# Two graph layers on one core: own messages' degree and bias at ScalarE, v's bias through Wo once, one clear for a set of semaphores, a score buffer of its own for the last unit

## Chip, cores and metric

One core of one Trainium2 chip. The metric is the device time of one execution in microseconds; of several runs the median. Engines are written PE (TensorE), DVE (VectorE), ACT (ScalarE), POOL (GpSimd) and SP (SyncE, which issues the DMAs).

## What is computed

Eight batches of 1024 nodes with 256 features go through two residual layers over one adjacency matrix: masked attention with 8 heads of 32, then a message layer.

```python
h = jnp.maximum(_layernorm(x, axis=-1), 0.0)
q = split_heads(h @ Wq.T + bq); k = ...; v = split_heads(h @ Wv.T + bv)
scores = jnp.where(adj == 0, -inf, einsum('bhqd,bhkd->bhqk', q, k) * scale)
out = einsum('bhqk,bhkd->bhqd', softmax(scores), v)
x = x + (out @ Wo.T + bo)
h = jnp.maximum(_layernorm(x, axis=-1), 0.0)
mi = einsum('bkd,od->bko', h, Wi); mj = einsum('bkd,od->bko', h, Wj)
deg = a.sum(axis=1)
x = x + deg[None, :, None] * (mi + b) + einsum('ij,bjo->bio', a, mj)
```

The rows of a softmax add up to one, so a bias on v adds `bv @ Wo.T` to every row of `out @ Wo.T`.

## The kernel before

The program is a row of rounds on every engine: SETUP (weights, adjacency, q, k, v of batch 0), FIRST (batch 0), MIDDLE[1] and MIDDLE[0] in a loop of three turns (batches 1 to 6), LAST (batch 7), REST (what is left of batch 7). A round with attention has 64 steps; a step is a unit, one head by 128 queries. In step s, PE makes the scores of unit s (L629, `s_ps`, two buffers), transposes six eighths of unit s-2's exponentials (L640) and multiplies them by v (L662, L668); DVE adds the mask and takes the row maximum (L979), copies part of the transposes of unit s-2 (L986) and casts the last quarter of unit s-1's exponentials to 16 bits (L995); ACT copies the other part (L834) and takes the exponentials (L828); POOL makes the low 16-bit half of that quarter (L1167), which a transposing DMA of SP then turns. A masked row lies in one of three buffers of `probs`, by `buffer(u)`: u mod 3, but the last unit, 63, uses buffer 1, so it waits until unit 61 has been read, and the next round's unit 1 waits until 63 has been.

Side pieces share the PSUM bank `side_ps`, one each one or two steps: q, k, v of the next batch (kinds q, k, v), the output product (o), the messages of a tile of 128 nodes (m) and the neighbour sums (a). Two tables by hand, FRONT (turning of h, q, k, v of four pairs of tiles) and TAIL (o, turning, and the two m), set the step of each. A round does the pairs 0 and 1 of its own batch's tail and the pairs 2 and 3 of the batch before. Each engine runs its list in order; only semaphores tie them.

After a v piece ACT copies it from PSUM (L875), POOL adds the bias, two instructions (L1147), and for the last pair splits it in two 16-bit halves (L1152, L1154). After an m piece ACT copies 512 columns (L901); DVE and POOL split the neighbour half; POOL makes `deg * (mi + b)` of the own half with a sum, a product and a sum (L412, L414, L417). In REST, DVE does these.

Semaphores come in two sets, one per round parity. In step 24 POOL waits that all semaphores of the round before have reached their totals, clears each with an instruction of its own, and lets the other engines go on at the round's end:

```python
pool.wait_ge(s_arrive, 4)
for name, value in reached.items():
    pool.wait_ge(semaphores[name], value)
for name in reached:
    pool.sem_clear(semaphores[name])
```

SP loads the next batch's k and q for heads 0 to 3 in steps 57 to 60, those for heads 4 to 7 in steps 0 to 3.

## Time and profile before

| | us |
|---|---|
| median of 3 runs | 1470.85 (1464.4 to 1473.36) |
| the profiled execution, its own time | 1470.2 |
| span of its trace | 1468.4 |
| PE busy | 1287.6 |
| DVE busy | 1190.0 |
| ACT busy | 1087.7 |
| POOL busy | 912.7 |

The span runs from the first to the last instruction; 1.8 us of the execution lie around it. A busy share is a mean over stages with different limits, so it does not say what a stage waits for: 64 steps of a batch take some 174 us, 2.7 us each, and which engine ends last changes from step to step.

### The profile page before, as it was taken

Reading aid. Unit: us, or ns where it says so; the run is one execution under the profiler, and the core shown is the slowest. Engines: PE = TensorE matmul, PEld = TensorE weight load, DVE = VectorE, ACT = ScalarE, POOL = GpSimd, SP = SyncE. Lnnn points to the kernel's source line nnn. Section 1 sums busy time; section 2 is a strip of 40 time slices with the busy share of each in tenths; the row PEclk is TensorE's granted clock in tenths of the full one; section 3 lists DMA queues with packets and bytes.
Section 4 is the critical chain, followed back from the end, with each engine's and each line's share of the span. In section 5 each row is a group of like instructions: output and inputs, shape, how many; then the busy total and the mean of one; then the engine's idle time right before and its main releaser. Section 6 shows DMA issues by size and latency. Waiting matters only on the chain.

```text
span 1468.4 us, 34691 instructions
## 1 busy us (share of the span) xinstructions
PE 1287.6 (88%) x11840; PEld 873.5 (59%) x11840; DVE 1190.0 (81%) x2836; ACT 1087.7 (74%) x2034; POOL 912.7 (62%) x1333
## 2 busy tenths in 40 slices
PE   3478997999889997889989998799998999889985
PEld 2345664567556674557756675456755577555654
DVE  5379897978888887788889788598889888887872
ACT  4278886878778886678868778587877788787862
POOL 1245585855857666676768658386586767674561
PEclk9889999999999999999999999799999999999998
DMA  6685569554885449855596547955488554943341
GB/s 220 170 153 110 100 126 181 115 113 91 171 160 106 106 105 160 156 94 110 109 208 126 110 90 151 154 112 114 94 172 175 94 116 102 204 95 66 71 83 44
DMA packets 459682, 184.89 MB, mean 126 GB/s; under 512 B 360416, under 2 KB 442848, under 8 KB 459488
## 3 DMA queue, kind: packets, MB, share of 16 engines
q1 hardware_dynamic: 459488, 182.49, 62.3%
q8 instruction: 100, 1.64, 0.5%
q14 instruction: 94, 0.77, 0.2%
HBM read 64.95 MB, written 33.55 MB: 67 GB/s over the span
## 4 chain that ended last, share of the span: by engine, by line
PE 44%; POOL 16%; DVE 14%; issue 12%; DMA 7%; POOLq 2%; SPq 2%; ACT 2%; DVEq 0%; another core or an unknown queue 0%; ACTq 0%
PE t_ps L640 11%; PE s_ps L629 8%; PE o_ps L662 7%; POOL probs L1167 6%; PE side_ps L766 6%; DVE probs L979 4%; PE side_ps L715 4%; DMA h_t<-h 3%; DVE probs L995 2%; PE side_ps L741 2%; DMA k_op<-qk_next 2%; DVE probs_t L986 2%; PE o_ps L668 2%; DVE stats L1017 1%; POOLq L1207 1%
## 5 line engine op out<-in xcount | busy, mean ns | idle before, releaser
L979 DVE CUSTOM_DVE_ANT_0 probs<-s_ps,mask_add 128x1024 f32<-128x1024 f32 x512 | 625.4, 1221 | 181.9 <-PE s_ps L629 122.2
L828 ACT ACTIVATE probs<-probs,neg_max 128x1024 f32<-128x1024 f32 x512 | 590.4, 1153 | 191.0 <-DVE neg_max L979 188.8
L1167 POOL TENSOR_TENSOR probs<-probs 128x256 f16<-128x256 f32 x512 | 359.1, 702 | 410.1 <-DVE probs L995 366.3
L640 PE MATMUL t_ps<-ident,probs 128*128 128x128 f32 x3072 | 445.8, 279 | 49.7 <-DVE probs_t L986 30.1
L640 PEld LDWEIGHTS t_ps<-ident,probs 128*128 128x128 f32 x3072 | 366.5, 143 | 195.1 <-issue 62.9
L834 ACT COPY probs_t<-t_ps 128x512 f32<-128x512 f32 x512 | 296.6, 579 | 96.8 <-PE t_ps L640 82.3
L629 PE MATMUL s_ps<-k_op,q_op 128*128 128x512 f16 x1024 | 315.0, 390 | 43.0 <-DMA k_op<-qk_next 30.1
L986 DVE COPY probs_t<-t_ps 128x256 f32<-128x256 f32 x512 | 211.5, 413 | 1.4 <-PE t_ps L640 1.1
L662 PE MATMUL o_ps<-probs_t,v_op 128*32 128x256 f32 x3072 | 207.0, 387 | 4.2 <-DVE o L1007 3.5
L995 DVE CAST probs<-probs 128x256 f16<-128x256 f32 x512 | 190.5, 372 | 3.8 <-DMA probs_t<-probs 3.7
L629 PEld LDWEIGHTS s_ps<-k_op,q_op 128*128 128x128 f16 x1024 | 86.7, 99 | 138.4 <-issue 61.5
L662 PEld LDWEIGHTS o_ps<-probs_t,v_op 128*32 128x32 f32 x3072 | 82.8, 109 | 69.8 <-issue 37.9
L715 PE MATMUL side_ps<-h_t,w 128*128 128x256 f16 x720 | 96.5, 288 | 31.0 <-DMA h_t<-h 30.3
L766 PE MATMUL side_ps<-msg,adj_t 128*128 128x256 f16 x960 | 116.8, 274 | 3.3 <-POOL msg L404 3.3
L766 PEld LDWEIGHTS side_ps<-msg,adj_t 128*128 128x128 fp8e4 x960 | 94.3, 99 | 15.6 <-issue 4.8
L715 PEld LDWEIGHTS side_ps<-h_t,w 128*128 128x128 f16 x720 | 73.1, 103 | 43.8 <-DMA h_t<-h 33.1
L828 ACT ACTIVATION_READ_ACCUMULATOR probs<-probs,neg_max 128x1 f32 x512 | 97.0, 189 | 0.0
L754 PE MATMUL side_ps<-w,h_t 128*128 128x512 f16 x372 | 91.4, 382 | 0.8 <-DMA h_t<-h 0.8
L866 ACT ACTIVATE qk<-side_ps,bias_qk 128x256 f32<-128x256 f32 x120 | 49.3, 460 | 30.2 <-PE side_ps L715 26.6
L383 POOL TENSOR_TENSOR h<-h 128x512 f16<-128x512 f32 x58 | 69.0, 1189 | 0.0
L388 POOL TENSOR_TENSOR qk<-qk 128x512 f16<-128x512 f32 x56 | 64.7, 1156 | 0.0
L1174 POOL TENSOR_TENSOR base<-base,m 128x256 f32<-128x256 f32 x64 | 47.9, 748 | 24.1 <-DVE base L417 12.6
(78 smaller groups left out, 1317.2 us busy)
## 6 DMA issues: line engine op xcount, KB each, us to landing
x_in<-in_x SPq DMA_DIRECT2D x64, 256.0 KB, 3.1
qk_next<-qk SPq DMA_DIRECT2D x64, 256.0 KB, 2.6
q_op<-qk_next SPq DMA_DIRECT2D x60, 256.0 KB, 5.1
k_op<-qk_next SPq DMA_DIRECT2D x60, 256.0 KB, 5.7
probs_t<-probs SPq DMA_TRANSPOSE x512, 2.5
out<-base SPq DMA_DIRECT2D x32, 256.0 KB, 2.4
v_next<-m SPq DMA_DIRECT2D x24, 256.0 KB, 2.9
v_op<-v_next SPq DMA_DIRECT2D x16, 384.0 KB, 4.9
```

What stands on the lines that cost most here:

```text
L629: mm = pe.matmul(s_ps[:, u % 2, 512 * c:512 * c + 512], q_op[:, h, at:at + P], k_op[:, h, 512 * c:512 * c + 512], start=True, stop=True)
L640: mm = pe.transpose(t_ps[:, half, P * j:P * j + P], probs[:, buffer(u), P * k:P * k + P], ident32[:, :])
L662: pe.matmul(o_ps[at, 0:2 * P], v_op[:, g, t, at], probs_t[:, k % 2, hh, t, :], start=(t == 0), stop=False)
L715: mm = pe.matmul(bank[:, 2 * P * g:2 * P * g + 2 * P], w16[:, w_part, c, col:col + P], turned[:, h_part, :, c, :], start=(i + c == 0), sto ...
L754: mm = pe.matmul(bank[:, :], turned[:, h_part, tile % 2, c, :], w16[:, w_part, c, WI:WI + 2 * D], start=(i + c == 0), stop=(i == 2 and c = ...
L766: mm = pe.matmul(bank[:, 0:D], adj_t[:, j, P * i:P * i + P], msg16[:, j, part, :], start=(j + part == 0), stop=(j == NT - 1 and part == 1))
L828: nc.scalar.activation(at, at, ACT.Exp, bias=neg_max[:, u:u + 1], scale=-1.0, accum_out=row_sum[:, u:u + 1]).then_inc(r.now["exp"], 1)
L834: nc.scalar.copy(probs_t[:, u // 8 % 2, hh, 0:4, P * qt:P * qt + P], t_ps[:, 0, :].rearrange("p (k q) -> p k q", k=4)).then_inc(r.of(u)["c ...
L979: nc.vector.tensor_tensor_reduce(out=probs[:, buffer(u), :], in0=s_ps[:, u % 2, :], in1=mask_add[:, 2 * qb + qt, :], scale=-1.0, scalar=3e ...
L986: nc.vector.tensor_copy(probs_t[:, u // 8 % 2, hh, 4:KT, P * qt:P * qt + P], t_ps[:, 1, 0:(KT - 4) * P].rearrange("p (k q) -> p k q", k=KT ...
L995: nc.vector.tensor_copy(probs16[:, u % 4, 0, :], probs[:, buffer(u), KT * P:N]).then_inc(r.of(u)["phi"], 1)
L1167: nc.gpsimd.tensor_tensor(probs16[:, u % 4, 1, :], probs[:, buffer(u), KT * P:N], probs16[:, u % 4, 0, :], ALU.subtract).then_inc(r.of(u)[ ...
```

## The change

The own half of a message is copied with the degree as a scale per partition (ACT, `deg_scaled`); `deg * b` is made by ACT for each tile (`spread_own_bias`, at the step of the tail's turning and the next) and added to `base` by POOL (`add_own_bias`); POOL then adds the own half with one sum. No bias is added to v: in SETUP, `bv @ Wo` is added to `bias_o`; for the last pair the 16-bit high half comes from PSUM by ACT, before the 32-bit copy. The waits for the round before are spread over the steps 16 to 23, and one instruction clears a whole set. Unit 63's scores lie in the second half of `msg16`. In the tables, k of pair 0 moves from step 9 to 8, the output product of pair 3 from 8 to 9 and its turning from 15 to 16.

```diff
-FRONT = ((6, 7, 9, 11), (18, 23, 27, 31), (24, 35, 39, 43), (34, 47, 51, 53))
-TAIL = ((34, 52, 55, 57), (44, 57, 59, 61), (5, 12, 13, 15), (8, 15, 17, 19))
+FRONT = ((6, 7, 8, 11), (18, 23, 27, 31), (24, 35, 39, 43), (34, 47, 51, 53))
+TAIL = ((34, 52, 55, 57), (44, 57, 59, 61), (5, 12, 13, 15), (9, 16, 17, 19))
...
+        def add_own_bias(eng, r, order, tile):
+            i = r.plan.messages(tile)
+            eng.wait_ge(r.now["ownbias"], i)
+            eng.wait_ge(r.now["relu"], order + 1)
+            eng.tensor_tensor(base[:, tile, :], base[:, tile, :], own_bias[:, :], ALU.add).then_inc(r.now["self"], 1)
...
-            eng.tensor_tensor(copy, copy, bias_msg[:, :], ALU.add).then_inc(r.now["self"], 1)
             eng.wait_ge(r.now["self"], i)
-            eng.tensor_scalar(copy, copy, deg[:, tile:tile + 1], 1.0 / W_SCALE, ALU.mult,
-                              ALU.mult).then_inc(r.now["scaled"], 1)
-            eng.wait_ge(r.now["scaled"], i)
-            eng.tensor_tensor(base[:, tile, :], copy, base[:, tile, :], ALU.add).then_inc(r.now["base"], 1)
+            eng.tensor_tensor(base[:, tile, :], base[:, tile, :], copied(r.plan, "m", tile)[:, 0:D],
+                              ALU.add).then_inc(r.now["base"], 1)
+        def probs_of(u):
+            if u % UNITS == UNITS - 1:
+                return msg16[:, NT // 2:NT, :, :].rearrange("p t a c -> p (t a c)").bitcast(F32)
+            return probs[:, u % UNITS % 3, :]
...
+                if 2 * n >= KT:
+                    act.wait_ge(r.now["qkept"], 64)
+                    nc.scalar.activation(v16[:, 0, :, :].rearrange("p t c -> p (t c)"), bank[:, :], ACT.Copy,
+                                         scale=1.0 / W_SCALE).then_inc(r.now["vhi"], 1)
...
-                nc.scalar.copy(m32[:, use % 2, :], bank[:, :]).then_inc(r.now["m32"], 1)
+                nc.scalar.activation(m32[:, use % 2, 0:D], bank[:, 0:D], ACT.Copy, scale=deg_scaled[:, tile:tile + 1])
+                nc.scalar.copy(m32[:, use % 2, D:2 * D], bank[:, D:2 * D]).then_inc(r.now["m32"], 1)
+            def spread_own_bias(r, tile):
+                i = r.plan.messages(tile)
+                if i > 1:
+                    act.wait_ge(r.now["self"], i - 1)
...
+                nc.scalar.activation(own_bias[:, :], bias_msg[:, :], ACT.Copy, scale=deg[:, tile:tile + 1]
+                                     ).then_inc(r.now["ownbias"], 1)
...
-                if r.known("tp", before + 1):
+                if u == UNITS - 1:
+                    if r.plan.prev:
+                        dve.wait_ge(r.now["sum32"], NT)
+                elif r.known("tp", before + 1):
...
-            def clear(semaphores, reached):
+            def all_reached(r, s):
+                reached = sorted(r.before.totals().items())
+                share = -(-len(reached) // (CLEAR - FINISHED))
+                for name, value in reached[share * (s - FINISHED):share * (s - FINISHED) + share]:
+                    pool.wait_ge(r.was[name], value)
+            def clear(semaphores):
                 pool.wait_ge(s_arrive, 4)
-                for name, value in reached.items():
-                    pool.wait_ge(semaphores[name], value)
-                for name in reached:
-                    pool.sem_clear(semaphores[name])
+                numbers = [semaphores[name].num for name in round_sems]
+                pool.sem_clear(range(numbers[0], numbers[0] + len(numbers)))
```

On POOL in a middle round, at step 24, before (L1167 is the low half, L388 that of q, L1207 the clears):

```order
L1167 TENSOR_TENSOR probs<-probs 128x256 x2
L388 TENSOR_TENSOR qk<-qk 128x512
L1207 ISA x61
L1208 ISA
L1167 TENSOR_TENSOR probs<-probs 128x256
```

and with the change, where L1223 and L395 are those two lines and L1273 is the clear of the set:

```order
L1223 TENSOR_TENSOR probs<-probs 128x256 x2
L395 TENSOR_TENSOR qk<-qk 128x512
L1273 ISA
L1274 ISA
L1223 TENSOR_TENSOR probs<-probs 128x256
```

61 clears become one.

On POOL in a middle round, steps 11 to 14, around the first m piece, before (L1147 v's bias, L383 the low half of h, L404 that of the message):

```order
L1167 TENSOR_TENSOR probs<-probs 128x256 x2
L1127 TENSOR_SCALAR var_eps<-mean_var 128x2
L1130 TENSOR_TENSOR rstd<-var_eps,minus_half 128x2
L1147 TENSOR_TENSOR m<-m,bias_v 128x256 x2
L1167 TENSOR_TENSOR probs<-probs 128x256
L383 TENSOR_TENSOR h<-h 128x512
L1167 TENSOR_TENSOR probs<-probs 128x256
L404 TENSOR_TENSOR msg<-m,msg 128x256
L412 TENSOR_TENSOR m<-m,bias_msg 128x256
L414 TENSOR_SCALAR m<-m,deg 128x256
L417 TENSOR_TENSOR base<-m,base 128x256
```

and with the change (L418 adds `own_bias`, L424 the own half):

```order
L1223 TENSOR_TENSOR probs<-probs 128x256 x2
L1191 TENSOR_SCALAR var_eps<-mean_var 128x2
L1194 TENSOR_TENSOR rstd<-var_eps,minus_half 128x2
L418 TENSOR_TENSOR base<-base,own_bias 128x256
L1223 TENSOR_TENSOR probs<-probs 128x256
L418 TENSOR_TENSOR base<-base,own_bias 128x256
L1223 TENSOR_TENSOR probs<-probs 128x256
L390 TENSOR_TENSOR h<-h 128x512
L411 TENSOR_TENSOR msg<-m,msg 128x256
L424 TENSOR_TENSOR base<-base,m 128x256
L1223 TENSOR_TENSOR probs<-probs 128x256 x2
```

Four instructions go (L1147 twice, L412, L414) and two come (L418), one and two steps before the message; h's low half comes a step later.

On ACT in a middle round, from step 53 on, before (L875 v's copy, L852 the relu, L901 a message's copy):

```order
L828 ACTIVATE probs,row_sum<-probs,neg_max 128x1024
L875 ACTIVATE m<-side_ps 128x512
L852 ACTIVATE h<-base,neg_mean,rstd 128x256
L834 COPY probs_t<-t_ps 128x4x128
L828 ACTIVATE probs,row_sum<-probs,neg_max 128x1024
L852 ACTIVATE h<-base,neg_mean,rstd 128x256
L834 COPY probs_t<-t_ps 128x4x128
L828 ACTIVATE probs,row_sum<-probs,neg_max 128x1024
L901 COPY m<-side_ps 128x512
```

and with the change:

```order
L855 ACTIVATE probs,row_sum<-probs,neg_max 128x1024
L904 ACTIVATE qk<-side_ps 128x512
L906 ACTIVATE m<-side_ps 128x512
L944 ACTIVATE own_bias<-bias_msg,deg 128x256
L879 ACTIVATE h<-base,neg_mean,rstd 128x256
L861 COPY probs_t<-t_ps 128x4x128
L855 ACTIVATE probs,row_sum<-probs,neg_max 128x1024
L879 ACTIVATE h<-base,neg_mean,rstd 128x256
L861 COPY probs_t<-t_ps 128x4x128
L855 ACTIVATE probs,row_sum<-probs,neg_max 128x1024
L934 ACTIVATE m<-side_ps,deg_scaled 128x256
L935 COPY m<-side_ps 128x256
```

Three more instructions stand between the exponentials of units 53 and 55 and the end of the message's copy; a fourth (L944 of step 52) stands just ahead.

## Rows read from the trace of the kernel before

**Rows 1.** Stretches of batch 2: us, busy of PE, PEld, DVE, ACT, POOL, PEclk, DMA, GB/s.
```profile
442.67:462.92 20.25, 18.95 (x164) 11.29 (x157) 19.84 (x47) 16.54 (x31) 18.80 (x29) 1.00 0.61 112
...
500.30:519.60 19.30, 19.30 (x197) 14.43 (x195) 15.77 (x37) 16.73 (x33) 10.63 (x15) 1.00 0.44 97
...
540.40:555.40 15.00, 14.50 (x138) 9.42 (x140) 13.94 (x33) 13.21 (x26) 12.36 (x18) 1.00 0.60 132
...
sum 166.95, PE 158.10 PEld 108.19 DVE 144.01 ACT 132.62 POOL 114.34; mean PE 15.81 PEld 10.82 DVE 14.40 ACT 13.26 POOL 11.43
```

**Rows 2.** Timeline of POOL around the clear of batch 2 (start, us, what, idle before).
```profile
470.10 1.16 POOL L388 TENSOR_TENSOR qk<-qk 128x512 f16<-128x512 f32 x1
477.04 0.67 POOL L1167 TENSOR_TENSOR probs<-probs 128x256 f16<-128x256 f32 x1 [5.79 <-remote]
```

**Rows 3.** The clears' line: duration min/median/max, first and last start.
```profile
L1207 POOLq EVENT_SEMAPHORE_RANGE_CLEAR  x500: 44/44/48, 134.0 to 1464.4; - x167
```

**Rows 4.** Timeline of DVE, batch 2: masks of units 25, 27, 29.
```profile
469.73 1.23 DVE L979 CUSTOM_DVE_ANT_0 probs<-s_ps,mask_add 128x1024 f32<-128x1024 f32 x1
...
477.89 1.23 DVE L979 CUSTOM_DVE_ANT_0 probs<-s_ps,mask_add 128x1024 f32<-128x1024 f32 x1 [3.56 <-POOL probs L1167]
...
482.59 1.22 DVE L979 CUSTOM_DVE_ANT_0 probs<-s_ps,mask_add 128x1024 f32<-128x1024 f32 x1
```

**Rows 5.** Timeline of DVE, batch 2: masks of units 37 and 41.
```profile
502.54 1.23 DVE L979 CUSTOM_DVE_ANT_0 probs<-s_ps,mask_add 128x1024 f32<-128x1024 f32 x1
...
512.19 1.23 DVE L979 CUSTOM_DVE_ANT_0 probs<-s_ps,mask_add 128x1024 f32<-128x1024 f32 x1
```

**Rows 6.** A stretch of batch 1, 4 us behind its clear; columns as rows 1.
```profile
308.20:311.60 3.40, 3.40 (x18) 2.24 (x15) 3.40 (x13) 2.87 (x6) 2.45 (x5) 0.50 0.69 166
```

**Rows 7.** Timelines of POOL and ACT at the program's end.
```profile
1464.93 0.72 POOL L1174 TENSOR_TENSOR base<-base,m 128x256 f32<-128x256 f32 x1 [5.68 <-remote]
...
1459.81 0.38 ACT L908 ACTIVATE m<-side_ps 128x256 f32<-128x256 f32 x1 [1.36 <-PE side_ps L766]
```

**Rows 8.** Timeline of all engines at the end of SETUP.
```profile
60.57 0.60 ACT L875 ACTIVATE m<-side_ps 128x512 f32<-128x512 f32 x1 [0.47 <-PE side_ps L726]
...
64.63 0.36 SPq L506 DMA_DIRECT2D v_next<-qk  x1
```

**Rows 9.** Timeline where batch 2 begins: scores of units 0, 1; mask of 1; first q.
```profile
399.52 0.59 PE L629 MATMUL s_ps<-k_op,q_op 128*128 128x512 f16 x2 [3.90 <-DMA k_op<-qk_next]
...
402.85 1.06 PE L629 MATMUL s_ps<-k_op,q_op 128*128 128x512 f16 x2
...
404.70 1.22 DVE L979 CUSTOM_DVE_ANT_0 probs<-s_ps,mask_add 128x1024 f32<-128x1024 f32 x1 [1.90 <-PE t_ps L640]
...
421.98 2.74 PE L715 MATMUL side_ps<-h_t,w 128*128 128x256 f16 x12 [2.64 <-DMA h_t<-h]
```

**Rows 10.** Groups by line: busy us, mean ns of one, idle before.
```profile
L995 DVE CAST probs<-probs 128x256 f16<-128x256 f32 x512 | 190.5, 372 | 3.8 <-DMA probs_t<-probs 3.7
...
L866 ACT ACTIVATE qk<-side_ps,bias_qk 128x256 f32<-128x256 f32 x120 | 49.3, 460 | 30.2 <-PE side_ps L715 26.6 <-PE s_ps L726 2.3 <-DVE qk L388 1.4
...
L412 POOL TENSOR_TENSOR m<-m,bias_msg 128x256 f32<-128x256 f32 x60 | 44.4, 741 | 0.0
...
L852 ACT ACTIVATE h<-base,neg_mean,rstd 128x256 f32<-128x256 f32 x64 | 37.8, 594 | 6.9 <-DVE neg_mean L1026 6.9
...
L901 ACT COPY m<-side_ps 128x512 f32<-128x512 f32 x62 | 35.2, 568 | 2.4 <-PE side_ps L754 1.6 <-DVE base L417 0.8
L414 POOL TENSOR_SCALAR m<-m,deg 128x256 f32<-128x256 f32 x60 | 28.7, 478 | 6.1
...
L908 ACT ACTIVATE m<-side_ps 128x256 f32<-128x256 f32 x60 | 22.3, 371 | 6.5 <-PE side_ps L766 6.5
...
L1152 POOL CAST qk<-m 128x512 f16<-128x512 f32 x8 | 6.8, 853 | 0.5
```

**Rows 11.** The cast's line: duration min/median/max, first and last start.
```profile
L995 DVE CAST probs<-probs x512: 275/284/1061, 76.8 to 1421.0; 128x256 f16<-128x256 f32 x171
```

More of the change, by code:

```diff
@@ L215, in of @@
         return self.now if i >= 0 else self.was
-def buffer(u):
-    return 1 if u % UNITS == UNITS - 1 else u % UNITS % 3
 def buffer_before(u):
-    return {0: -4, 1: -1, 2: -2, UNITS - 1: UNITS - 3}.get(u, u - 3)
+    u_of_batch = u % UNITS
+    if u_of_batch == UNITS - 1:
+        return u - UNITS
+    return u - 3 if u_of_batch >= 3 else u - 4
 def gnn_kernel(nc, x, adj, w_t, b_qk, b_v, b_o, b_msg, ident, qk_dram, v_dram, out):
@@ L346, in gnn_kernel @@
             "v32",
-            "v",
             "vhi", "vlo",
@@ L639, in transposes @@
                         k = 4 * half + j
-                        mm = pe.transpose(t_ps[:, half, P * j:P * j + P], probs[:, buffer(u), P * k:P * k + P],
+                        mm = pe.transpose(t_ps[:, half, P * j:P * j + P], probs_of(u)[:, P * k:P * k + P],
                                           ident32[:, :])
@@ L756, in messages, with bias_of_v @@
                 mm.then_inc(r.now["side"], 1)
+            def bias_of_v():
+                pe.wait_ge(s_biasvhi, 1)
+                pe.wait_ge(s_biasvlo, 1)
+                for i, (v_part, w_part) in enumerate(TERMS):
+                    for c in range(KC):
+                        mm = pe.matmul(o_ps[:, 0:D], o16[:, v_part, c, 0:P], w16[:, w_part, c, WO:WO + D],
+                                       start=(i + c == 0), stop=(i == 2 and c == KC - 1))
+                mm.then_inc(s_biasps, 1)
             def neighbour_sums(r, i):
@@ L796, in a_round @@
                         adj_transposes(ADJ.index(s - 1))
+                    if r is SETUP and s == BIASES:
+                        bias_of_v()
                     if r.was and s == ARRIVE:
@@ L900, in copy_messages @@
                 copy_buffer_free(r, use)
-                nc.scalar.copy(m32[:, use % 2, :], bank[:, :]).then_inc(r.now["m32"], 1)
+                if r is FIRST and tile == 0:
+                    act.wait_ge(s_degscaled, 1)
+                nc.scalar.activation(m32[:, use % 2, 0:D], bank[:, 0:D], ACT.Copy, scale=deg_scaled[:, tile:tile + 1])
[4 more added lines that the diff above has]
+                    act.wait_ge(r.now["self"], i - 1)
+                elif r.known("self", 0):
+                    act.wait_ge(*r.count("self", 0))
+                nc.scalar.activation(own_bias[:, :], bias_msg[:, :], ACT.Copy, scale=deg[:, tile:tile + 1]
+                                     ).then_inc(r.now["ownbias"], 1)
             def copy_sums(r, i):
@@ L921, in side @@
                     copy_sums(r, i)
+                for t in range(2):
+                    for order, job in r.plan.norms_at(s, t):
+                        if job[0] == "tail":
+                            spread_own_bias(r, 2 * job[1] + t)
                 for t in range(2):
@@ L979, in mask_scores @@
                 nc.vector.tensor_tensor_reduce(
-                    out=probs[:, buffer(u), :], in0=s_ps[:, u % 2, :], in1=mask_add[:, 2 * qb + qt, :], scale=-1.0,
+                    out=probs_of(u), in0=s_ps[:, u % 2, :], in1=mask_add[:, 2 * qb + qt, :], scale=-1.0,
                     scalar=3e38, op0=ALU.add, op1=ALU.min, accum_out=neg_max[:, u:u + 1]).then_inc(r.now["masked"], 1)
@@ L1097, in a_round @@
                         adj_masks(ADJ.index(s - 1))
+                    if r is SETUP and s == BIASES:
+                        bias_of_v()
                     for k in r.plan.sums_at(s):
@@ L1159, in x_bias @@
                 pool.wait_ge(r.now[("x0", "x1")[norm % 2]], 16 * (norm // 2 + 1))
+                if r is FIRST and m == 0:
+                    pool.wait_ge(s_biaso, 1)
                 for t in range(2):
@@ L1190, in side @@
                 for n in r.plan.piece_at(s, "v", 1):
-                    v_bias(r, n)
+                    if 2 * n >= KT:
+                        v_lo(r, n)
+                for t in range(2):
+                    for order, job in r.plan.norms_at(s, t):
+                        if job[0] == "tail":
+                            add_own_bias(pool, r, order, 2 * job[1] + t)
                 if r.plan.own:
@@ L1218, in a_round @@
                         repeat_inverse(r, k)
+                    if r.was and FINISHED <= s < CLEAR:
+                        all_reached(r, s)
                     if r.was and s == CLEAR:
-                        clear(r.was, r.before.totals())
+                        clear(r.was)
             def make_up(r, plan):
```

64 lines of the change are left out of this document (37 added, 27 removed).

## The prediction

> **What bounds the kernel now.** I read the stretches of one batch first, then the chain of waits and the timelines of the places that it names. Over batch 2, PE is busy in 158.10 of 166.95 us, DVE in 144.01, ACT in 132.62, POOL in 114.34 [rows 1]. The reader is to see that this is not one limit. In steps 36 to 43 PE has no gap at all (19.30 of 19.30). In steps 14 to 21, where the messages of four tiles are made, DVE is busy in 19.84 of 20.25 us and POOL in 18.80, and PE waits. In steps 52 to 57 all but POOL are near their limit: PE 14.50, DVE 13.94, ACT 13.21 of 15.00 [rows 1].
>
> Besides these there are three kinds of stall that return in every batch. POOL does nothing for 5.79 us at step 24 while it waits and clears, and the mask of unit 27 waits 3.56 us for POOL's low half of unit 24 [rows 2, 4]. Where a batch begins, PE waits 3.90 us for k to land, and the mask of unit 1 waits 1.90 us for PE's transposes of unit 63 [rows 9]. And the program ends with a clear in front of the last result [rows 7].
>
> **The clears.** One clear takes 44 ns; the program has 500 [rows 3]. They and the waits before them hold POOL for 5.79 us [rows 2]. What this costs the batch is read from the masks. Units 25 to 29, which hold the clear, take 482.59 - 469.73 = 12.86 us [rows 4]; units 37 to 41, with the same side pieces (a sum in the first step, a k in the third) and no clear, take 512.19 - 502.54 = 9.65 us [rows 5]. So the clear costs 3.21 us in each of the batches 1 to 7: 22.5 us. In FIRST there is a clear too, of fewer names, and its masks show no wait for POOL there; I count nothing. Without the clear, this stretch would be PE's, as steps 36 to 43 are, so no other wait should take the place of this one: that is why I take the whole difference. The trace shows clears of one semaphore only. One instruction for the set costs between 44 ns and, if it worked through 61 of them one after the other, 61 x 44 ns = 2.7 us. I take the low end, since it is the same operation as the row's. At the high end, by proportion, 2.7/5.79 of the loss would stay, 10.5 us. The spread waits need no room on POOL: its sequencer runs ahead of it, and all of these semaphores reached their totals steps earlier.
>
> Some 4 us behind the clear of batch 1 the granted clock is 0.50 for 3.40 us, PE's lower level of the two [rows 6]; PE had just been idle. Behind the clears of batches 4 and 7 it is the same, behind the other four not. At half clock, 3.40 us do the work of 1.70; PE is not all of the path, so I take 1 us each, 3 us in all, between 0 and 5.
>
> **The end.** In REST the clear stands between the last sum and the last result: ACT has copied the sum at 1459.81 + 0.38 = 1460.19, the result begins at 1464.93 [rows 7]. Nothing else holds it. I take 4.74 less 0.1 for one clear and its signals: 4.6 us, straight off the end.
>
> **The start.** At the end of SETUP v's last pair is copied at 60.57, and its 16-bit halves are stored at 64.63, after which SP issues the loads that batch 0 waits for [rows 8]. Between them lie POOL's two sums of 0.74 (priced by L412, which has their form), a cast of 0.85 and the low half [rows 10]. The sums and the cast go, 2.3 us; a copy at ACT comes, 0.57 by L901 [rows 10]: 1.8 us less. An earlier v pair has the same two sums in front of SP's stores, 1.5 us, of which I count half, since the stores of k must land before these loads. I take 2.5, between 1 and 4. The new product `bv @ Wo` stands on PE, DVE and ACT while they wait for those loads, and costs nothing.
>
> **The last unit's buffer.** The mask of unit 1 need no longer wait until 63 is transposed. It would start when its own scores are done, at 402.85 + 1.06 and about 0.1 for the signal, 404.0, not at 404.70 [rows 9]: 0.7 us, which the exponential and the copies behind it inherit. But at step 7 PE waits 2.64 us for h to be turned by a DMA [rows 9], behind the loads of q, k and v, and there part of it is lost. Half of 7 x 0.7: 2.5 us, between 0 and 5. The mask of unit 63 gains nothing: PE waits for k there in any case [rows 9].
>
> **POOL's work against ACT's.** Per batch POOL loses 8 sums of 0.741 and 8 products of 0.478 (own messages), 8 sums of v's bias at 0.74 and the cast, 0.85, and gets 8 sums of 0.74: 5.9 + 3.8 + 5.9 + 0.9 - 5.9 = 10.6 us less [rows 10] of 114.34 [rows 1]. ACT gets 8 products of `deg * b`, 8 splits of a copy and one copy of 512 columns. The trace shows no ACT copy from SBUF with one scale per partition. Below it lies 0.371 (L908, a constant scale), above it 0.594 (L852, two operands per partition, from SBUF); I take 0.46, L866, one such operand [rows 10]. The split costs 0.46 + 0.37 - 0.57 = 0.26 more [rows 10]. So 8 x 0.46 + 8 x 0.26 + 0.57 = 6.3 us more a batch; by the bounds 5.6 to 7.4.
>
> Where does it fall? In steps 52 to 57 ACT gets three products, two splits and the copy: 1.4 + 0.5 + 0.6 = 2.5 us on 13.21 of 15.00 [rows 1]. That is more than the stretch holds, so some 0.7 us would spill into steps 58 to 62. In steps 14 to 21 it gets two products and three splits, 1.7 us on 16.54 of 20.25 [rows 1], while POOL's 18.80 falls by about 2, and DVE remains at its limit there. So POOL's relief and ACT's load fall into the same stretches. I take zero for both together, between -11 us (1.6 a batch: POOL no longer holds DVE) and +16 (2.3 a batch: ACT late in both stretches).
>
> The relief has a reason to be worth more. DVE's cast of 128x256 takes 284 ns in the median, but 372 in the mean and up to 1061 [rows 10, 11]: over 512 of them (372 - 284) x 512 = 45 us, most of it where POOL is busy. The Trainium skill (SBUF — State Buffer, section Who interferes with whom) says that a VectorE copy or cast in its two-port mode and a GpSimd instruction exclude each other for a whole instruction, and whichever starts second waits for the end of the first. By that rule the stretched casts are waits, and 10 of POOL's 114 us gone would take about a tenth of the 45 us, 4 to 5 us, with more from the other casts. The rows agree as to the size of a wait (1061 ns is a cast and one POOL instruction of 0.74), but they do not show how much of it PE would get.
>
> **Moved pieces.** k of pair 0 now comes one step behind q, so its copy at ACT waits until q's low half is done at POOL; in exchange the residual of pair 3 leaves step 8, where the chain of waits passed through it. PE and DVE do the same work. Both are within half a us; I take zero. The turning of pair 3 comes a step later and its message does not: two steps remain, as pair 1 has it.
>
> **The sum.** 22.5 + 3 + 4.6 + 2.5 + 2.5 + 0 = 35.1 us. The profiled execution took 1470.2, 1.8 more than its span, and lies 0.65 below the median of the runs, 1470.85. 1470.2 - 35.1 = 1435.
>
> **Rivals.**
>
> *DVE set free.* POOL's relief counts for more than ACT's load, by the cast's stretch. For it: DVE at its limit with POOL busy beside it. Against: ACT's new work stands in the same steps. It would give the -11 us above: 1424.
>
> *ACT eats a good part.* The products and splits delay the exponentials in steps 12 to 21 and 52 to 57, on which DVE's casts and PE's transposes wait. For it: 13.21 + 2.5 is over 15.00. Against: ACT has room one stretch later. It would give +16: 1451.
>
> *The one clear is as long as the many were.* Then only the spreading of the waits is gained. The stall keeps the 10.5 us above, the end 2.7, and the clock its 3: 1435 + 16.2 = 1451. For it: no row shows a clear of many. Against it: the row's 44 ns are the time of that same operation.
>
> *The crossed waits lock ACT to POOL* (the slower side). ACT's product for the second tile of a pair waits until POOL has added the first one's, since `own_bias` is a single buffer; POOL in turn waits for ACT. Behind ACT's wait stand the next copy and the next exponential, for which DVE and PE wait. Place: steps 13, 17, 53 and 58, four times a batch. It decides if POOL is over one step, 2.5 us, behind there. Then each costs up to 2.5 us: 10 a batch, of which ACT's gaps hide some; 7 a batch are 56 us in eight batches, against 35: 1491. Against it: with its work cut POOL is less far behind than before.
>
> **How the numbers follow.** About 1% can be told from no change: 14.7 us, so faster is below 1456, slower above 1486. I give the forecast 0.58, its own range 1425 to 1447; DVE set free 0.16; ACT 0.16; the long clear 0.05; the locked waits 0.05. Faster takes the first two, two thirds of the third and half of the fourth, 0.87; slower 0.03, of the fifth; the rest is 0.10. The range takes in the rivals at 1424 and 1451 with the bounds of the small terms: below, 2 of the clock, 2.5 of the buffer and 1.5 of the start make 1418, and I take 1417; above, 5 for the clock and the start make 1456.
>
> **What would show it.** Right: the masks of units 25 to 29 at 9.6 to 10 us, no wait for POOL at unit 27, POOL's 5.79 us gone; the last result right behind ACT's last copy; the first scores about 2.5 us earlier; steps 14 to 21 and 52 to 62 within 1 us of 20.25 and 26.70. Wrong: a range clear of microseconds; ACT without gaps and PE waiting for exponentials in steps 12 to 15 or 52 to 57; waits of ACT for POOL at the products; a new wait for h's turning at step 17.

## The result, and the profile after

The changed kernel takes 1452.11 us (median of 4 runs, 1450.08 to 1452.52) beside 1471.55 of the kernel before on the same chip: a ratio of 0.9874, 95% interval 0.984 to 0.9908. Its profiled execution took 1451.98 us, its span is 1450.2. The forecast was 1435 in a range of 1417 to 1456. So the sign and the range held, and of the 35 us that the sum promised, 19 came. The experiments below show that this is not one term of half its size: what the sum priced above zero was worth some 25 us of its 35, and of the two parts that it priced at zero one gave 18 to 19 more and the other took 25 back.

What the prediction said of single places first. The clear, on POOL around step 24 of batch 2 (as [rows 2]), the line of the clear, and DVE's masks of units 25, 27 and 29 (as [rows 4]):

```profile
464.75 1.16 POOL L395 TENSOR_TENSOR qk<-qk 128x512 f16<-128x512 f32 x1
466.29 0.67 POOL L1223 TENSOR_TENSOR probs<-probs 128x256 f16<-128x256 f32 x1 [0.39 <-DVE probs L1057]
```

```profile
L1273 POOLq EVENT_SEMAPHORE_RANGE_CLEAR  x9: 352/352/356, 131.5 to 1445.0; - x9
```

```profile
464.38 1.22 DVE L1041 CUSTOM_DVE_ANT_0 probs<-s_ps,mask_add 128x1024 f32<-128x1024 f32 x1
...
469.40 1.23 DVE L1041 CUSTOM_DVE_ANT_0 probs<-s_ps,mask_add 128x1024 f32<-128x1024 f32 x1 [0.43 <-PE s_ps L645]
...
474.69 1.22 DVE L1041 CUSTOM_DVE_ANT_0 probs<-s_ps,mask_add 128x1024 f32<-128x1024 f32 x1
```

POOL's 5.79 us are 0.39, and those wait for DVE, not for semaphores. The mask of unit 27 waits for PE, no longer for POOL. Units 25 to 29 take 474.69 - 464.38 = 10.31 us, where the comparison with units 37 to 41 led to expect 9.65 [rows 5] and before had 12.86. One clear of a whole set takes 352 ns, eight times the 44 of a single one. Behind the clear of batch 1 the granted clock is now 1.00 (as [rows 6], where it was 0.50):

```profile
303.50:311.00 7.50, 7.50 (x77) 5.21 (x76) 7.11 (x19) 6.26 (x13) 4.32 (x7) 1.00 0.49 125
```

The end (as [rows 7]), ACT's last copy and POOL's last result:

```profile
1446.26 0.38 ACT L952 ACTIVATE m<-side_ps 128x256 f32<-128x256 f32 x1 [1.36 <-PE side_ps L791]
1446.72 0.72 POOL L1230 TENSOR_TENSOR base<-base,m 128x256 f32<-128x256 f32 x1 [0.95 <-ACT m L952]
```

The result starts 0.08 us behind the copy's end, where 4.74 lay between. At the start (as [rows 8]) ACT makes the 16-bit half and the copy, POOL one low half, and SP's last store of SETUP comes at 62.85, not 64.63:

```profile
60.46 0.60 ACT L904 ACTIVATE qk<-side_ps 128x512 f16<-128x512 f32 x1 [2.03 <-DMA qk_next<-qk]
60.95 0.59 ACT L906 ACTIVATE m<-side_ps 128x512 f32<-128x512 f32 x1
61.62 1.15 POOL L1208 TENSOR_TENSOR qk<-m,qk 128x512 f16<-128x512 f32 x1 [20.25 <-ACT m L906]
62.85 0.36 SPq L520 DMA_DIRECT2D v_next<-qk  x1
```

Two stretches of batch 2 by the same units as [rows 1] (from unit 14 to 22 and 52 to 58; us, busy of PE, PEld, DVE, ACT, POOL, clock, DMA, GB/s):

```profile
436.59:457.56 20.97, 19.74 (x174) 11.82 (x173) 19.48 (x46) 19.09 (x42) 17.07 (x26) 1.00 0.55 112
532.43:547.00 14.57, 14.03 (x133) 9.11 (x132) 12.54 (x33) 14.39 (x30) 11.70 (x16) 1.00 0.68 145
```

Steps 14 to 21 are 0.7 us longer (20.97 against 20.25) and ACT fills 19.09 of them. In steps 52 to 57 ACT works in 14.39 of 14.57 us, and yet they are not longer than the 15.00 of before.

The places that nobody had named show in the waits by pair (who waits, for whom: us in all, times, the longest):

```profile
ACT qk L893 <- POOL qk L395: 17.9, 7, 2.8
...
ACT h L879 <- POOL h L390: 6.0, 6, 1.0
```

```profile
PE side_ps L757 <- ACT qk L893: 16.5, 6, 3.3
PE side_ps L770 <- DMA h_t<-h: 6.2, 7, 1.4
```

```profile
DVE probs L1041 <- POOL probs L1223: 1.2, 1, 1.2
```

ACT's wait for POOL at a copy of q or k is new: seven times, once in each batch that makes the next one's q and k. New too is ACT's wait for POOL at a copy of h, in the batches 1 to 6. PE waits at the output product for the copy of k, and at a message for the turned h: six times in step 13, at pair 2's message, and once, in batch 7, in step 17, at pair 3's. The last row is the other side of the result, for in the kernel before the same view had

```profile
DVE probs L979 <- POOL probs L1167: 34.9, 17, 3.9
```

The interval between two masks tells what such waits are worth, because every unit has one mask. Unit 9, from its mask to that of unit 10, takes 2.3 to 4.9 us longer in the batches 1 to 6 than before, and over all eight the difference is 21.8 us. One of them, in batch 4 (start, us, what, idle before):

```profile
762.38 0.84 ACT L893 ACTIVATE qk<-side_ps,bias_qk 128x256 f32<-128x256 f32 x2 [3.22 <-PE side_ps L731]
...
765.83 1.41 POOL L1217 TENSOR_TENSOR x_in<-x_in,bias_o 128x256 f32<-128x256 f32 x2
765.90 1.22 DVE L1041 CUSTOM_DVE_ANT_0 probs<-s_ps,mask_add 128x1024 f32<-128x1024 f32 x1 [0.56 <-PE s_ps L645]
...
767.20 1.15 POOL L395 TENSOR_TENSOR qk<-qk 128x512 f16<-128x512 f32 x1
768.47 0.84 ACT L893 ACTIVATE qk<-side_ps,bias_qk 128x256 f32<-128x256 f32 x2 [2.72 <-POOL qk L395]
...
769.45 1.80 PE L757 MATMUL side_ps<-w,o 128*128 128x256 f16 x12 [2.93 <-ACT qk L893]
...
770.15 1.16 ACT L855 ACTIVATE probs<-probs,neg_max 128x1024 f32<-128x1024 f32 x1
...
772.24 1.23 DVE L1041 CUSTOM_DVE_ANT_0 probs<-s_ps,mask_add 128x1024 f32<-128x1024 f32 x1 [0.26 <-PE s_ps L645]
```

The reader is to see a chain over four engines. ACT copies q (762.38) into `qk32`, the only buffer for q and k. Its low half is POOL's (767.20), but in front of it POOL adds `bias_o` to pair 3's residual (765.83, 1.41 us): that sum is issued one step ahead of the output product, and with the product moved to step 9 it has come into step 8. ACT waits 2.72 us to copy k. Batch 0, in which there is no pair 3 of a batch before and so no such sum, has the wait too, but of 1.35 us. Behind the wait stand the bank `side_ps`, which PE needs for the output product (2.93 us), and ACT's own next exponential (770.15). Unit 9's interval is 772.24 - 765.90 = 6.34 us.

Two theories were put to the chip. One: the tables cost some 25 us, by this chain and by the later turning of pair 3, and all else together is worth more than forecast. The other, which is the prediction's own rival and had named 1451: ACT's added copies eat the gain, and steps 9 to 21 are only where it shows.

### The profile page after: what moved, and what is told of

Its sections match the earlier page's. It is cut to its first block, busy times and chain, and to the rows that moved or that the text cites. A ratio compares the mean times of both kernels' runs of the same rounds, so it can differ in the third digit from the quotient of the medians.

```text
span 1450.2 us, 34342 instructions
## 1 busy us (share of the span) xinstructions
PE 1282.2 (88%) x11846; PEld 873.7 (60%) x11846; DVE 1165.4 (80%) x2831; ACT 1126.2 (78%) x2170; POOL 833.4 (57%) x1205
## 4 chain that ended last, share of the span: by engine, by line
PE 54%; DMA 7%; DVE 6%; ACT 6%; issue 5%; POOL 5%; SPq 1%; DVEq 0%; ACTq 0%; POOLq 0%; another core or an unknown queue 0%
PE t_ps L656 14%; PE s_ps L645 10%; PE o_ps L678 8%; PE side_ps L791 7%; DMA h_t<-h 5%; PE side_ps L770 4%; PE side_ps L731 4%; PE side_ps L757 2%; PE o_ps L684 2%; DVE probs L1041 2%; ACT probs L855 2%; POOL probs L1223 1%; ACT probs_t L861 1%; POOL h L390 1%; PE side_ps L742 1%
## 5 line engine op out<-in xcount | busy, mean ns | idle before, releaser
L1041 DVE CUSTOM_DVE_ANT_0 probs<-s_ps,mask_add 128x1024 f32<-128x1024 f32 x504 | 615.7, 1222 | 173.6 <-PE s_ps L645 156.4
L855 ACT ACTIVATE probs<-probs,neg_max 128x1024 f32<-128x1024 f32 x504 | 582.0, 1155 | 113.5 <-DVE neg_max L1041 111.6
L1223 POOL TENSOR_TENSOR probs<-probs 128x256 f16<-128x256 f32 x504 | 349.3, 693 | 428.3 <-DVE probs L1057 428.1
L656 PEld LDWEIGHTS t_ps<-ident,probs 128*128 128x128 f32 x3024 | 359.7, 143 | 172.9 <-issue 67.6
L656 PE MATMUL t_ps<-ident,probs 128*128 128x128 f32 x3024 | 429.8, 277 | 36.9 <-ACT probs_t L861 22.5
L1057 DVE CAST probs<-probs 128x256 f16<-128x256 f32 x504 | 172.3, 342 | 0.9 <-DMA probs_t<-probs 0.9
L731 PE MATMUL side_ps<-h_t,w 128*128 128x256 f16 x720 | 100.6, 296 | 33.2 <-DMA h_t<-h 33.2
L893 ACT ACTIVATE qk<-side_ps,bias_qk 128x256 f32<-128x256 f32 x120 | 49.4, 461 | 51.5 <-PE side_ps L731 30.1
L395 POOL TENSOR_TENSOR qk<-qk 128x512 f16<-128x512 f32 x56 | 65.3, 1165 | 4.2 <-DVE qk L1101 4.2
L757 PE MATMUL side_ps<-w,o 128*128 128x256 f16 x372 | 48.2, 281 | 18.4 <-ACT qk L893 16.5
```

The costliest lines, as they stand in the source:

```text
L656: mm = pe.transpose(t_ps[:, half, P * j:P * j + P], probs_of(u)[:, P * k:P * k + P], ident32[:, :])
L731: mm = pe.matmul(bank[:, 2 * P * g:2 * P * g + 2 * P], w16[:, w_part, c, col:col + P], turned[:, h_part, :, c, :], start=(i + c == 0), sto ...
L855: nc.scalar.activation(at, at, ACT.Exp, bias=neg_max[:, u:u + 1], scale=-1.0, accum_out=row_sum[:, u:u + 1]).then_inc(r.now["exp"], 1)
L1041: nc.vector.tensor_tensor_reduce(out=probs_of(u), in0=s_ps[:, u % 2, :], in1=mask_add[:, 2 * qb + qt, :], scale=-1.0, scalar=3e38, op0=ALU ...
L1057: nc.vector.tensor_copy(probs16[:, u % 4, 0, :], probs_of(u)[:, KT * P:N]).then_inc(r.of(u)["phi"], 1)
L1223: nc.gpsimd.tensor_tensor(probs16[:, u % 4, 1, :], probs_of(u)[:, KT * P:N], probs16[:, u % 4, 0, :], ALU.subtract).then_inc(r.of(u)["plo" ...
```

## The experiments

All ratios are to the kernel before on the same chip, with their 95% interval; an edit is shown against the kernel named. A difference of two ratios is uncertain by 0.35 to 0.4%, 5 to 6 us, by these intervals, so a part of 6 or 7 us is only just clear of nothing; the masks, which repeat from batch to batch, say where it lies.

**The old tables in the changed kernel.**

```diff
-FRONT = ((6, 7, 8, 11), ...
+FRONT = ((6, 7, 9, 11), ...
-TAIL = (..., (9, 16, 17, 19))
+TAIL = (..., (8, 15, 17, 19))
```

> The changed kernel with the two tables as they were (k of pair 0 in step 9, the output product of pair 3 in step 8 and its turning in step 15). By the theory that the moved pieces cost (step 9 longer by 19.4 us over seven batches and steps 14 to 21 by 6.4, both read from the masks), the time falls from 1452 to between 1426 and 1432, and unit 9's mask interval returns from 5.9 to about 2.7 us. By the rival that ACT's added copies cost it, the time stays within 3 us of 1452 and the same 20 us stand in steps 9 to 21 under other names.

1423.81 us, ratio 0.9701 (0.9677 to 0.9725), faster than both kernels and 2 us below the range expected. All of ACT's added work is still in it, so the rival falls. The same place, with the output product back in step 8:

```profile
745.00 0.84 ACT L893 ACTIVATE qk<-side_ps,bias_qk 128x256 f32<-128x256 f32 x2 [3.20 <-PE side_ps L731]
...
749.79 1.22 DVE L1041 CUSTOM_DVE_ANT_0 probs<-s_ps,mask_add 128x1024 f32<-128x1024 f32 x1
...
752.21 0.82 ACT L893 ACTIVATE qk<-side_ps,bias_qk 128x256 f32<-128x256 f32 x2
752.47 1.23 DVE L1041 CUSTOM_DVE_ANT_0 probs<-s_ps,mask_add 128x1024 f32<-128x1024 f32 x1
```

ACT copies k without a wait, 7.2 us behind q instead of 6.1, and unit 9 takes 2.68 us. One step later for k is earlier for all that stood behind it.

**The new tables alone, in the kernel before** (the same two lines, the other way).

> The kernel before with the two new tables and nothing else of the change. By the theory of the moved pieces it is slower than before by the same 19 to 26 us: 1490 to 1498. By the rival, that the tables cost only where ACT carries the new copies, it stays within 4 us of 1471.

1493.62 us, ratio 1.0169 (1.014 to 1.0197). The tables cost 1.69% of some 1469 here, 24.8 us, and 0.9874 - 0.9701 = 1.73%, 25.4 us, in the changed kernel. Within the uncertainty the tables cost the same with the rest of the change and without it. The wait is the same, in a kernel whose ACT has none of the new copies:

```profile
ACT qk L866 <- POOL qk L388: 17.2, 7, 2.8
```

**Only the later turning** (the old tables, but pair 3 at (8, 16, 17, 19)).

> As the kernel with the old tables, but with the turning of pair 3 left in step 16: only the lateness of h's turning is kept. By the theory of the moved pieces this is 6 to 7 us slower than the kernel with the old tables (steps 14 to 21, where PE's messages waited 6.2 us for the turned h), so 1432 to 1439. By the rival (ACT's load) it equals the kernel with the old tables and both equal 1452 within 3 us. If the loss in steps 14 to 21 is inherited from step 9, it equals the kernel with the old tables near 1430.

1432.69 us, ratio 0.9744 (0.9719 to 0.9769): 0.43%, 6.3 us, above the old tables. By the masks units 14 to 18 are 0.8 to 1.3 us longer in each of the batches 1 to 7, 6.9 in all. So the turning has a price of its own. But it is not the turned h that comes late, as was expected: PE waits for it in step 17 in batch 7 alone (1.13 us; the other wait of its row is pair 2's in step 13, 1.07). In the batches 1 to 6 it is ACT and DVE that wait. The two rows of waits, and the place in batch 4:

```profile
ACT h L879 <- POOL h L390: 4.8, 6, 0.8
```

```profile
PE side_ps L770 <- DMA h_t<-h: 2.2, 2, 1.1
```

```profile
772.58 0.56 DVE L1095 CAST h<-h 128x512 f16<-128x512 f32 x1 [0.39 <-ACT h L879]
...
774.96 0.60 ACT L879 ACTIVATE h<-x_in,neg_mean,rstd 128x256 f32<-128x256 f32 x1 [0.80 <-POOL h L390]
```

Pair 3's h is made a step later as well, so its relu and its cast now stand between the masks of units 14 and 15, beside pair 2's message, and its low half comes just ahead of the next pair's relu, which needs the same single buffer. How the 0.9 us a batch divides among these, no run shows.

**POOL's sum behind q's low half** (the changed kernel with its tables).

```diff
-                for m in r.plan.piece_at(s, "o", -1):
-                    x_bias(r, m)
                 for order, _ in r.plan.norms_at(s, -6):
...
                         qk_lo(pool, r, n, 0)
+                for m in r.plan.piece_at(s, "o", -1):
+                    x_bias(r, m)
```

> The changed kernel with its new tables, but in a step POOL adds bias_o to the residual of the output product behind q's low half, no longer in front of it (they meet in step 8 alone, 1.41 us). If POOL's sum ahead of q's low half is what holds ACT's copy of k, and through ACT the bank of the output product, 1.4 us in each of seven batches go and what hangs on them: 1452 less 8 to 14, so 1438 to 1444. If the copy of k one step behind q is the cost by itself (q's high half and low half cannot be done in one step), it gains under 4: 1448 to 1452. If ACT's load is the cost, 1452.

1438.94 us, ratio 0.9793 (0.9768 to 0.9818): 0.81%, 11.9 us, come back by the order of two instructions. What is left of the chain:

```profile
763.19 1.16 POOL L395 TENSOR_TENSOR qk<-qk 128x512 f16<-128x512 f32 x1
...
764.31 1.40 POOL L1217 TENSOR_TENSOR x_in<-x_in,bias_o 128x256 f32<-128x256 f32 x2
764.46 0.84 ACT L893 ACTIVATE qk<-side_ps,bias_qk 128x256 f32<-128x256 f32 x2 [1.42 <-POOL qk L395]
```

The wait of k's copy is 1.42 us now: that is k one step behind q with a single buffer. So of the 25.4 us, 11.9 are the sum in front, 6.3 the turning, and the rest, 0.9793 - 0.9744 = 0.49%, 7.2 us, k and the output product having changed places; these two were not tried apart.

**The clear alone, in the kernel before** (waits spread over steps 16 to 23, one instruction for the set).

> The kernel before with only the clear changed: its waits spread over steps 16 to 23 and one instruction for the set. By the terms of the prediction 22.5 + 3 + 4.6 us go, 30.1 us; by the masks of the changed kernel 20.6 + 2.7 + 4.8 = 28 us: 1440 to 1443. If a part of the gain at units 25 to 29 came from ACT's or POOL's changed work, it gains under 22 us: above 1448.

1446.55 us, ratio 0.985 (0.9824 to 0.9876): 22.0 us less, between 18 and 26: less than the 28 to 30 expected. The traces of the two kernels differ by more. In the profile of this one units 25 to 29 give 20.5 us in seven batches, units 29 to 36 another 2.9 and the end 4.3; its span is 26.2 shorter, and the DMA waits where a batch begins take up part of what the masks gain.

**Its two halves apart.** First the waits spread and the 61 single clears left in step 24; then one clear, with all waits in front of it as before:

```diff
+                    if r.was and FINISHED <= s < CLEAR:
+                        all_reached(r, s)
-                for name, value in reached.items():
-                    pool.wait_ge(semaphores[name], value)
```

> The kernel before with the waits spread over steps 16 to 23 and the 61 single clears left in step 24. If the clears by themselves hold POOL (61 x 44 ns = 2.7 us or more), most of the 5.79 us stay behind and the gain is under 14 us: above 1456. If the waits in front of them were the greater part, it gains 18 us or more: below 1452.

```diff
-                for name in reached:
-                    pool.sem_clear(semaphores[name])
+                pool.sem_clear(range(numbers[0], numbers[0] + len(numbers)))
```

> The kernel before with one instruction that clears the set, and all waits left in step 24 in front of it. The other half of the same question: if the clears are the cost, it gains nearly all of 28 us, 1441 to 1446; if the waits are, it gains under 14 us: above 1456. If the two halves share one limit (POOL's stall shows in PE's path only above some 2.5 us), each half alone gains more than half, and their sum is over 28 us.

1448.76 us, ratio 0.9863 (0.9833 to 0.9892), and 1445.78 us, ratio 0.9847 (0.9821 to 0.9874). Each half alone is worth nearly as much as both (20.1 and 22.5 us against 22.0), so the two halves sum to far more than 28: they share one limit. POOL at step 24 of batch 2 with the single clears:

```profile
466.53 1.16 POOL L388 TENSOR_TENSOR qk<-qk 128x512 f16<-128x512 f32 x1
470.82 0.67 POOL L1167 TENSOR_TENSOR probs<-probs 128x256 f16<-128x256 f32 x1 [3.13 <-DVE probs L995]
```

and with the waits in one place:

```profile
466.87 0.68 POOL L1167 TENSOR_TENSOR probs<-probs 128x256 f16<-128x256 f32 x1 [1.86 <-remote]
```

The row of the first names DVE as the releaser, but it is the clears that held POOL: without them the same gap is 0.39. The records of the semaphore instructions, in the kernel before at the same place, give the two halves by themselves (L1205 the waits, L1207 the clears; first and last start at the end of the first part):

```profile
L1205 POOLq EVENT_SEMAPHORE  x31: 17/43/43, 469.6 to 472.2; - x31
```

```profile
L1207 POOLq EVENT_SEMAPHORE_RANGE_CLEAR  x61: 44/44/44, 472.3 to 476.6; - x61
```

The waits took 2.6 us and the clears 4.3, since a clear that is listed with 44 ns starts only 0.07 us after the last. The first 1.6 us of both together ran beside POOL's low half of q, which ends at 470.10 + 1.16 = 471.26 [rows 2]; what was left is the stall. A stall of 1.86 or 3.13 us hides there behind what POOL is ahead, and units 25 to 29 are shorter by 20.5 and 20.0 us in seven batches, as with both; 5.79 did not hide. The half us between 20.5 and 20.0 lies all in batch 7, where POOL stood for 4.05 us behind the single clears; the 3.13 of the batches 1 to 6 cost nothing. At the end little hides, and there the halves come nearer to adding: 1.7 us less with the waits spread, 3.8 with one clear, 4.3 with both.

**The last unit's own buffer.** Once added to the kernel with the clear alone, once taken out of the changed kernel with the old tables:

```diff
-    return {0: -4, 1: -1, 2: -2, UNITS - 1: UNITS - 3}.get(u, u - 3)
+    if u_of_batch == UNITS - 1:
+        return u - UNITS
+    return u - 3 if u_of_batch >= 3 else u - 4
...
-                    out=probs[:, buffer(u), :], ...
+                    out=probs_of(u), ...
```

> The kernel before with the clear changed and, besides, the last unit's scores in a buffer of their own; no other part of the change. The prediction's term for the buffer is 2.5 us, between 0 and 5, below the kernel with the clear alone. What then stays to 1424, the changed kernel with the old tables, is the work moved from POOL to ACT with the earlier start: 12 us if the buffer is worth 5 and about 17 if it is worth nothing, where the prediction had 2.5 for the start and zero for the work.

> The changed kernel with the old tables, without the last unit's own buffer (unit 63 in buffer 1 again). By the prediction's term it is 2.5 us slower than 1424, between 0 and 5. By the pair of kernels with and without the buffer on the old messages (1444.7 against 1446.6, both uncertain by some 4) between 0 and 4. If the earlier loads leave the mask of unit 1 as the last wait of the batch's start, it is worth more here: 5 us or above, 1429.

Added: 1444.72 us, ratio 0.9842 (0.9811 to 0.9872), 0.08% or 1.2 us below the clear alone. Taken out: 1427.79 us, ratio 0.9713 (0.9689 to 0.9736), 0.12% or 1.8 us above. Neither difference is outside its uncertainty; both are near the 2.5 of the sum.

**Own messages as before**, in the changed kernel with the old tables: one copy of 512 columns at ACT, a sum, a product and a sum at POOL.

```diff
-                nc.scalar.activation(m32[:, use % 2, 0:D], bank[:, 0:D], ACT.Copy, scale=deg_scaled[:, tile:tile + 1])
-                nc.scalar.copy(m32[:, use % 2, D:2 * D], bank[:, D:2 * D]).then_inc(r.now["m32"], 1)
+                nc.scalar.copy(m32[:, use % 2, :], bank[:, :]).then_inc(r.now["m32"], 1)
...
-                            spread_own_bias(r, 2 * job[1] + t)
...
-                            add_own_bias(pool, r, order, 2 * job[1] + t)
```

> The changed kernel with the old tables, in which the own half of a message is made as before: one copy of 512 columns at ACT, and a sum, a product and a sum at POOL; no product of degree and bias. What stays of the change is v's bias through Wo, the clear and the last unit's buffer. Between the kernel with clear and buffer (1444.7) and the changed one with the old tables (1423.8) lie 21 us. If they come from the own messages (POOL's relief, by which DVE is set free), this kernel is at 1438 or above and the gain in steps 10 to 14 and 58 to 62 goes with them. If they come from v's bias (v is stored without waiting for POOL's sums, so the loads of k and q at the end of a batch start 1.6 us earlier), this kernel stays at 1424 to 1432 and the masks of unit 63 and 0 keep theirs.

1430.96 us, ratio 0.9743 (0.972 to 0.9766). So of the 20.7 us between the kernel with clear and buffer and this kernel's parent, v's bias gives 0.99%, 14.5 us (1.4 of them before the first mask), and the own messages 0.42%, 6.2 us. Where v's bias gives them the masks tell: in units 58 to 62 it is 6.0 us over the batches, in units 10 to 13 5.6, at unit 63 another 5.7; a part is taken back where a batch begins. They do not gain in one way. This is POOL with the bias sums, in the kernel with clear and buffer, and the mask of unit 61:

```profile
541.79 1.41 POOL L1154 TENSOR_TENSOR m<-m,bias_v 128x256 f32<-128x256 f32 x2
...
556.27 1.30 POOL L1174 TENSOR_TENSOR probs<-probs 128x256 f16<-128x256 f32 x2
557.11 1.22 DVE L986 CUSTOM_DVE_ANT_0 probs<-s_ps,mask_add 128x1024 f32<-128x1024 f32 x1 [1.39 <-POOL probs L1174]
```

From the bias sums to unit 61 POOL has no gap longer than 0.16 us, so what stands first in its list delays the low half that the mask waits for, 14 us later. Without the sums and the cast POOL has caught up by then:

```profile
548.22 0.67 POOL L1201 TENSOR_TENSOR probs<-probs 128x256 f16<-128x256 f32 x1 [0.23 <-DVE probs L1035]
548.26 1.21 DVE L1019 CUSTOM_DVE_ANT_0 probs<-s_ps,mask_add 128x1024 f32<-128x1024 f32 x1
```

In units 10 to 13 no mask waits for POOL. There two instructions of DVE last longer while POOL's two bias sums run:

```profile
437.94 1.47 POOL L1154 TENSOR_TENSOR m<-m,bias_v 128x256 f32<-128x256 f32 x2
...
438.38 0.45 DVE L1002 CAST probs<-probs 128x256 f16<-128x256 f32 x1
438.75 0.68 DVE L1033 SCALAR_TENSOR_TENSOR neg_mean<-mean_var,rstd 128x2 f32<-128x2 f32 x1
```

and without the sums:

```profile
431.17 0.28 DVE L1035 CAST probs<-probs 128x256 f16<-128x256 f32 x1
431.37 0.15 DVE L1066 SCALAR_TENSOR_TENSOR neg_mean<-mean_var,rstd 128x2 f32<-128x2 f32 x1
```

That is 0.17 + 0.53 = 0.70 us, all that unit 13's interval lost, and it is the same in each of the batches 0 to 6: 4.9 us of the 5.6. Which wait gives the 5.7 at unit 63 the runs do not settle.

The own messages cost 3.4 us in units 52 to 62 and give more than that back where a batch begins. Why there, the runs do not settle: PE waits there for k and for h's turning by DMA, and those waits differ by several us between the profiles of near kin.

**The loads of k and q a step earlier**, in the changed kernel with the old tables, for a version beyond it.

```diff
-LOAD_QK = (57, 58, 59, 60), (0, 1, 2, 3)
+LOAD_QK = (56, 57, 58, 59), (0, 1, 2, 3)
```

> The changed kernel with the old tables and the loads of k and q for heads 0 to 3 one step earlier (56 to 59). PE waited for that load 20.5 us in seven places, up to 8.8. If the time of the load's issue sets its landing, up to one step each, 2.3 us in the places that wait over it, goes, and the turned h of step 7 takes part of it back: 1412 to 1420. If the loads end by what stands ahead of them in the DMA queues, or the turned h absorbs all, within 3 us of 1424.

1422.07 us, ratio 0.9683 (0.9661 to 0.9706): not told apart from the kernel with the old tables. In its profile unit 63's interval is 8.1 us shorter over the batches, and units 5 to 8, where PE waits for the turned h, are 6.7 longer.

## Why the prediction was half right

**The clears, 22.5 us, and the clock, 3: right by the masks.** In them units 25 to 29 gave 20.5 and units 29 to 36 2.9 in the seven batches, alone as well as with the rest. Of the 2.9 the batches 1 and 4 have 1.3 each, two of the three in which the clock had fallen; the third's share would lie in units 25 to 29 of batch 7, which gave 4.36 us where the others gave 2.55 to 2.86. By the medians the clear with the end gave 22.0 (18 to 26) of 30.1; the masks and the end add up to 27.7, and what makes up the difference is open. The loss was read from the masks (3.21 us), not from POOL's 5.79, and that was the right reading. But the range's high end put the loss in proportion to the stall: 2.7 us of clears should have kept 10.5. Measured, 3.13 us of stall kept nothing in six batches and 4.05 in the seventh kept 0.5. In this place a stall has a threshold, not a price per us.

**One clear, 44 ns: wrong by eight** (352), and without any effect, since 352 ns vanish in the same slack. The high bound, 61 x 44 ns = 2.7 us, was too low: the 61 clears took 4.3, as their starts show.

**The end, 4.6 us: right** (4.3 alone, 4.8 with the whole change, from the last mask). **The start, 2.5: near** (the first mask 1.8 us earlier). **The buffer, 2.5: right within what can be measured** (1.2 and 1.8).

**POOL's work against ACT's, zero: mis-sized.** Between the kernel with clear and buffer and the one with the old tables lie 20.7 us; without the start's 1.4 to 2.3 some 18 to 19 are this term, beyond its bound of 11. What failed is the reading ahead of it, "In steps 52 to 57 all but POOL are near their limit". It rested on POOL's busy share of the stretch, 12.36 of 15.00 [rows 1], when POOL in fact had hardly a gap from v's bias sums to unit 61. Its idle time lay in the first steps of the stretch, before v came. The 34.9 us of masks that waited for POOL were 25.7 at the clears (seven of 3.45 to 3.87), 4.2 at unit 61 in three batches and 5.0 at unit 63; the prediction took up the first part alone. The reason that it gave for a larger relief, DVE's stretched instructions, did come true in units 10 to 13, 4.9 us, though only 7 x 0.17 = 1.2 of them from the cast that it had named; it let ACT's load cancel the whole.

**Moved pieces, zero: this is the step that failed.** "PE and DVE do the same work. Both are within half a us; I take zero" priced the two pieces on PE and DVE, and k's copy only by its wait for q's low half. It did not look at what else the table moves: POOL's sum of `bias_o` is issued a step ahead of the output product, so it landed in front of that same low half. The prediction even said that the residual leaves step 8, as if that were a gain; its sum had just come in. What followed cost 11.9 us (the sum in front) and 7.2 (k behind q in one buffer, with the output product moved), mostly at unit 9. "Two steps remain, as pair 1 has it" was wrong as well: by the table the turning is at 16 and the message at 17, one step, as pair 2 has it. It cost 6.3 us, though hardly where "a new wait for h's turning at step 17" was to show it: that came in batch 7 alone, 1.43 us. In the batches 1 to 6 what came late was the making of h ahead of the turning, on ACT, DVE and POOL, which the prediction did not look at.

**The rivals.** "ACT eats a good part" named 1451, and 1452 was measured, yet it was not the cause: with all of ACT's work the old tables give 1424. "DVE set free" named 1424, which is what the change is worth without the tables, and its mechanism is a part of that, 4.9 us at unit 13 by the rows above. The casts got shorter over the whole program:

```profile
L1057 DVE CAST probs<-probs 128x256 f16<-128x256 f32 x504 | 172.3, 342 | 0.9 <-DMA probs_t<-probs 0.9
L944 ACT ACTIVATE own_bias<-bias_msg,deg 128x256 f32<-128x256 f32 x64 | 32.5, 508 | 0.0
```

342 ns in the mean where it was 372 [rows 10]. The Trainium skill (SBUF — State Buffer, section Who interferes with whom) has a VectorE cast in its two-port mode and a GpSimd instruction shut each other out for a whole instruction; the cast of 0.45 us beside POOL's sums, 0.28 without, agrees with that. But it is not all: unit 61 gained because its mask had waited for POOL's place in its own list. The crossed waits between ACT and POOL came as named, 26.0 us in 43 places, all of them POOL's; ACT never waited for POOL at the products. What they cost by themselves no run shows:

```profile
POOL base L418 <- ACT own_bias L944: 26.0, 43, 4.6
```

ACT's product of degree and bias takes 508 ns, inside the bounds of 371 and 594 and above the 460 taken.

**The sum once more.** Measured by ratios: clear 22.0, buffer 1.2, v's bias with the start 14.5, own messages 6.2, tables -25.4: 18.5 us, and 1 - 0.9874 of 1469 is 18.5. Forecast for the same: 30.1, 2.5, 2.5 and zero, zero. The clear came 8 us short in the runs, POOL's relief 18 us over (with the start), the tables 25 short: errors of both signs, which leave the forecast 17 us off. That the range held was luck in part: without POOL's unforeseen 18 the time would have lain above it.

## What to carry to other kernels

When a table moves a piece, list everything that is issued at an offset from its step, on every engine, and look at what that now stands in front of: here 1.41 us on an engine with room, ahead of a single buffer's release, cost 12 us over the program. Look in the same way at what an engine's work does to the instructions that run beside it: two sums on POOL made DVE 0.70 us slower without any wait. Read slack from the time since an engine last waited, not from its busy share of a stretch; a stall inside the slack is free, and two stalls that are each free may not be free together. And when the measured time matches a rival, undo the rival's cause before believing it.

## What the runs showed of the hardware

One instruction that clears a range of 60 or 61 semaphores takes 352 to 369 ns. A clear of one is listed with 44 [rows 3], but 61 in a row take 4.3 us (472.3 to 476.6), 0.07 each; with the waits spread some 1.6 of that passed beside POOL's low half of q, and POOL stood still for 2.7 us more than with the one instruction (3.13 against 0.39 us). The waits were not free either: 31 wait instructions in one place took 2.6 us (469.6 to 472.2), 0.09 each, and with the one clear behind them POOL's next instruction started 1.86 us late, of which the clear is 0.37. The first of them started at 469.6, while POOL worked until 471.26, so POOL's sequencer had run ahead of its engine there, as the prediction had it; spread over eight steps the waits left no gap of their own.

Two sums of 128x256 on POOL made a cast of 128x256 on DVE last 0.45 us in place of 0.28, and an instruction of 128x2 with two operands 0.68 in place of 0.15. DVE's idle time does not show this; only the lengths of its instructions do.
